# Splitting the q, k, up and down projections of a six-layer transformer stack into 32-column products

## What was changed

Each q, k, up and down product is written as four products, one for each 32 columns of its stationary operand (for the up products 32, 32, 32 and 18). They write 32 partitions of the output bank each and read the same moving operand. The semaphore is raised by the last of the four. Nothing else changes.

```diff
+def by_columns(nc, out, weights, moving, start=True, stop=True):
+    count = weights.shape[-1]
+    for lo in range(0, count, 32):
+        hi = min(lo + 32, count)
+        last = nc.tensor.matmul(out[lo:hi], weights[:, lo:hi], moving, start=start, stop=stop)
+    return last
...
                 for i in (1, 0):
-                    nc.tensor.matmul(banks[:, i, :], xs[0][:], wqk[:, i * INNER:i * INNER + C],
-                                     start=True, stop=True).then_inc(S["qk"], 1)
+                    by_columns(nc, banks[:, i, :], xs[0][:], wqk[:, i * INNER:i * INNER + C]).then_inc(S["qk"], 1)
...
                     for vg in range(2):
-                        last = nc.tensor.matmul(banks[0:MC, pair[vg], :], w1[:, 2 * m + vg, :], nm[k],
-                                                start=True, stop=True)
+                        last = by_columns(nc, banks[0:MC, pair[vg], :], w1[:, 2 * m + vg, :], nm[k])
                     last.then_inc(M["up"], 1)
...
-                        last = nc.tensor.matmul(banks[:, DOWN[k], :], w2[:, m, :], hid[k][m],
-                                                start=(m == 0), stop=(m == MG - 1))
+                        last = by_columns(nc, banks[:, DOWN[k], :], w2[:, m, :], hid[k][m], m == 0, m == MG - 1)
...
                     def project(i):
-                        nc.tensor.matmul(banks[:, i, :], x[:], wqk[:, i * INNER + hh * C:i * INNER + (hh + 1) * C],
-                                         start=True, stop=True).then_inc(S["qk"], 1)
+                        by_columns(nc, banks[:, i, :], x[:], wqk[:, i * INNER + hh * C:i * INNER + (hh + 1) * C]).then_inc(S["qk"], 1)
```

## The computation

```python
for i in range(DEPTH):                                   # DEPTH = 6
    x = attn_layer(shift_tokens(x), Wqkv[i], q_scale[i], k_scale[i], Wo[i]) + x
    x = ffn_layer(shift_tokens(x), ln_g[i], ln_b[i], W1[i], b1[i], W2[i], b2[i]) + x

def attn_layer(x, Wqkv, qs, ksc, Wo):                    # 16 heads of 64, windows of 32
    q, k, v = split(x @ Wqkv, 3)                         # 128 -> 3 * 1024
    q, k = l2norm(q) * qs, l2norm(k) * ksc               # then rotary on both
    return local_attention(q, k, v) @ Wo                 # keys: own window and the one before

def ffn_layer(x, g, bln, W1, b1, W2, b2):
    a, gate = split(layernorm(x, g, bln) @ W1 + b1, 2)   # 128 -> 2 * 341
    return a * gelu(gate) @ W2 + b2                      # 341 -> 128
```

## Baseline

| what | value |
|---|---|
| time, median of 3 runs (range) | 3769.0 us (3768.25 to 3772.03) |
| the profiled execution: time, span | 3771.24 us, 3769.4 us |
| TensorE matmuls (PE), busy | 3680.9 us, 98% of the span |
| TensorE weight loads (PEld), busy | 2340.5 us, 62% |
| VectorE, ScalarE, GpSimd, busy | 84%, 75%, 68% |
| q and k projections in the steps (line 1360) | 812.6 us, 1512 matmul records |
| up products (line 1339), down products (line 1348) | 266.6 us with 576 records, 137.8 us with 288 records |
| granted TensorE clock, mean | 0.998 of full speed |

### Its profile

The page is one execution under the profiler, slowest core; times in us unless marked ns, Lnnn a source line. Parts: engine busy times, 40 slices in busy tenths (PEclk is TensorE's granted clock), DMA queues, the critical chain, the costliest instruction groups (busy, mean ns, idle before and its releaser), DMA issues.

```text
span 3769.4 us, 154793 instructions
## 1 busy us (share of the span) xinstructions
PE 3680.9 (98%) x61511; PEld 2340.5 (62%) x61527; DVE 3166.7 (84%) x5396; ACT 2833.4 (75%) x6448; POOL 2546.8 (68%) x2454
## 2 busy tenths in 40 slices
PE   8999999999999999999999999999999999999999
PEld 5666666666656666556666466666466665566664
DVE  6886668999879999779999689998699997799996
ACT  7885768888758888568888488887488885688883
POOL 4552347888648888558888378887378885588882
PEclk9999999999999999999999999999999999999999
DMA  2000000000000000000000000000000000000000
GB/s 81 0 0 1 0 1 1 0 6 0 1 24 1 5 1 0 24 2 0 6 0 1 24 2 0 6 0 1 24 1 0 6 0 24 2 0 6 0 0 23
DMA packets 11813, 25.71 MB, mean 7 GB/s; under 512 B 2268, under 2 KB 6536, under 8 KB 10896
## 3 DMA queue, kind: packets, MB, share of 16 engines
q1 hardware_dynamic: 11664, 23.59, 1.8%
HBM read 21.49 MB, written 2.10 MB: 6 GB/s over the span
## 4 chain that ended last, share of the span: by engine, by line
PE 82%; ACT 1%; issue 1%; DVE 1%; POOL 1%; ACTq 0%; DVEq 0%
PE banks L1379 20%; PE banks L1360 19%; PE banks L1418 9%; PE banks L1368 9%; PE banks L1437 8%; PE banks L1339 7%; PE banks L1392 5%; PE banks L1348 3%; POOL w_t L1238 1%; PE banks L1327 1%; PE banks L1470 1%; DVE w_t L1608 1%; PE banks L1319 0%; PE banks L1268 0%; DVE w_ss L1648 0%
## 5 line engine op out<-in xcount | busy, mean ns | idle before, releaser
L1222 POOL TENSOR_TENSOR w_t<-w_t 128x512 f32<-128x512 f32 x768 | 979.7, 1285 | 370.0 <-DVE w_t L1608 275.8
L1608 DVE TENSOR_TENSOR w_t<-banks,w_tab 128x512 f32<-128x512 f32 x1512 | 944.1, 685 | 199.1 <-ACT w_sq L1762 192.3
L1238 POOL TENSOR_TENSOR w_t<-w_t,w_rn 128x512 f32<-128x512 f32 x768 | 785.7, 1044 | 258.3 <-ACT w_rn L1804 250.6
L1379 PE MATMUL banks<-w_vo,w_xs 128*32 128x256 f32 x12096 | 810.2, 384 | 8.0 <-issue 0.2
L1360 PE MATMUL banks<-w_qk,w_xs 128*128 128x512 f32 x1512 | 812.6, 619 | 1.8 <-issue 1.7
L1368 PEld LDWEIGHTS banks<-ident,w_t 128*128 128x128 f32 x3072 | 381.4, 140 | 418.9 <-issue 408.0
L1755 ACT ACTIVATE w_us<-banks 128x512 f32<-128x512 f32 x756 | 450.0, 595 | 168.2 <-PE banks L1379 163.5
L1379 PEld LDWEIGHTS banks<-w_vo,w_xs 128*32 128x32 f32 x12096 | 345.4, 109 | 232.5 <-issue 121.1
L1368 PE MATMUL banks<-ident,w_t 128*128 128x128 f32 x3072 | 461.3, 273 | 14.2 <-POOL w_t L1238 11.6
L1648 DVE TENSOR_REDUCE w_ss<-w_sq 128x16 f32<-128x1024 f32 x378 | 457.5, 1210 | 0.0
L1418 PE MATMUL banks<-w_us,w_prT 128*32 128x128 f32 x10752 | 420.5, 273 | 7.2 <-issue 5.8
(11 more groups left out here) (226 smaller groups left out, 5964.8 us busy)
## 6 DMA issues: line engine op xcount, KB each, us to landing
w_qk<-w_qk_in SPq DMA_DIRECT2D x6, 1024.0 KB, 4.8
w_v<-w_v_in SPq DMA_DIRECT2D x6, 512.0 KB, 5.7
w_o<-w_o_in SPq DMA_DIRECT2D x6, 512.0 KB, 6.4
m_w<-m_w_in SPq DMA_DIRECT2D x6, 342.0 KB
xT<-x_in SPq DMA_DIRECT2D x4, 512.0 KB, 5.9
out<-kept SPq DMA_DIRECT2D x8, 256.0 KB, 2.0
m_w<-m_w_in SPq DMA_DIRECT2D x6, 171.0 KB
r_tab<-r_tab_in SPq DMA_DIRECT2D x1, 512.0 KB
```

The costliest lines, as they stand in the source:

```text
L1222: nc.gpsimd.tensor_tensor(v1, v1, v2[:, :, ::-1, :], ALU.add).then_inc(S["added"], 1)
L1238: nc.gpsimd.tensor_tensor(v1, v1, rn[j % 2][:, i * HALF:(i + 1) * HALF].unsqueeze(2) .broadcast_to([P, HALF, WD]), ALU.mult).then_inc(S["n ...
L1379: last = nc.tensor.matmul(banks[WIN * g:WIN * (g + 1), 2, lo:lo + 2 * P], x[:, WIN * w:WIN * (w + 1)], wvo[:, first:first + 2, :].rearrang ...
L1608: nc.vector.tensor_tensor(dst[j % 2][:, i * C:(i + 1) * C].rearrange("p (h d) -> p h d", d=WD), src, tab[:, 2 * t + cs, i * WD:(i + 1) * W ...
```

## A guess before measuring

The prediction took TensorE to bound the kernel throughout; about 150 us from the q projections in 378 steps and about 35 us from the MLP gave about +180 us, so 3945 us, between 3850 and 4060.

## On the chip

Change in run time: +3.0%.

| what | before | after |
|---|---|---|
| time, median of 4 runs each (range) | 3768.6 us (3766.9 to 3772.0) | 3881.3 us (3877.9 to 3883.0) |
| ratio, 95% interval | 1 | 1.0297, 1.0279 to 1.0315 |
| profiled span | 3769.4 us | 3876.0 us |
| PE busy | 3680.9 us, 98% | 3781.4 us, 98% |
| PEld busy | 2340.5 us | 2158.4 us |

The account below looks back on a forecast made before the run.

Parts of the forecast that it names:

- its 180 us: Whole kernel: the sum of all terms, about +180 us, slower with a chance of 0.92.
- TensorE bounds the kernel: Whole span: TensorE is busy for 98%, so whatever its sequence gains or loses in a step moves the end.
- the stream itself costs the same: Split products: four column groups run side by side, so passing the columns should cost the same as over the full array.
- full after full is free: TensorE, full-array products in a row: no switch cost; four transposes take 0.44 us ahead of the q projection.
- a switch in costs 0.09 us: From full array to column groups: four transposes ahead of the values take 0.53 us, not 0.44, so 0.09 a switch.
- a switch back 0.16 to 0.26: From groups to full array: 0.16 us, or 0.26 together with the slower first full product after it.
- four products would start staggered: Split q projection: up to 0.2 us more a step if its four products start staggered.
- some 0.4 was predicted: Split q projection between transposes: 0.09 plus 0.16 to 0.26, up to 0.2 for stagger; about 150 us over 378 steps.
- the rival of the prediction: Group weights load under running transposes, middle switches vanish, a 0.26 us switch goes in 378 steps: about 3670 us; faster: chance 0.05.
- the k projection comes out about even: Attention step: k's switch back moves from ahead of it to behind it, about nothing, between -0.1 and +0.05 us.
- the other engines have slack: DVE, ACT and POOL have slack, so none of TensorE's added time is given back there.
- 48 chunks of the MLP at 0.7 us, 35 us: MLP: each of 48 chunks gets two pairs of switches, some 0.7 us, about 35 us in all.

## Review

### Why the kernel became slower, and by less than predicted

**The main cause: each change of TensorE between the full array and column groups costs, and the change put two more of them in every attention step and four into every chunk of the MLP's loop.** The prediction named this cause and the direction; its 180 us were 113 in the event, 3881 us where 3945 were predicted, within the range of 3850 to 4060. That the time fell into the range owes something to its width: the terms that cost were all too large. The proof of the cause is in the neighbours. The q projection stands between full-array transposes; split alone it cost 98 us. The k projection stands between column groups and transposes; split alone, with as many added products, it cost 5 us. And q split into two products of 64 columns, with a third of the added records, cost 96 us. Added records do cost something: with the values' products halved, which adds 32 records a step and no change of width, the steps in which TensorE waits for no other engine grew by 0.11 us, 0.003 a record. At that price the 6 records that a projection gains are worth 0.02 us.

**That TensorE bounds the kernel and that the stream itself costs the same: right, but for one wait (below).** In the MLP a run of four up products takes 3.45 us split where it took 3.44 whole: four groups of 32 columns run side by side at the full array's rate.

**That full after full is free, that a switch in costs 0.09 us and a switch back 0.16 to 0.26: right. That four products would start staggered, for up to 0.2 us more: wrong.** Splitting q added 0.09 us ahead of it, 0.14 within it and 0.05 to the transposes behind it. The last two are the switch back, 0.19; together it is 0.28 us where some 0.4 was predicted. The four groups start within 0.02 us of each other, since the first passes of all four run ahead of the second ones; no run shows the stagger of 0.2 us. On the way back the first product after the switch waits for its own weight load: a transpose's record is then 0.33 us long in place of 0.27, a projection's 0.70 in place of 0.59. The upper bound of 0.26 carried the projection's 0.10 over to transposes. Here the 378 steps make 107 us.

The trace shows what is lost. Among products of the same shape the next weight load starts under the running product: 0.11 us ahead of its matmul for the q projection before. Across a change of shape it starts with its matmul, 0.20 us behind the start of the last transpose, which itself holds the array for 0.11. So the rival of the prediction, in which group weights load under the running transposes and the switches vanish (3670 us), did not come about. The Trainium skill, TensorEngine Tiling (Array Packing), under Key Properties, says that changing the tiling mode drains TensorE, and that different tiles can load weights and multiply in parallel. Both agree with these traces: 0.09 us at the boundary, and four groups that start within 0.02.

**That the k projection comes out about even, between -0.1 and +0.05 us: right.** Its switch moved from ahead of it to behind it: 0.10 us less from the start of the stage ahead to its end, 0.05 more in the transposes behind, so some -0.05 us a step of TensorE's own time.

**That the other engines have slack, so that nothing is given back: wrong.** In half of the steps, those that do not transpose a finished result, TensorE already waited 0.11 us for GpSimd, which weights the probabilities that are transposed next. With TensorE slower by 0.24 us a step, that wait went away, so these steps grew from 7.094 to 7.220 us only, the others from 7.089 to 7.327. Over some 186 steps that took 20 us off the loss. The same wait swallowed in those steps what splitting k alone gained, and it went away too when only the values' products were halved: those steps did not grow then, the others by 0.11 us. The list of waits does not hold it: the record of the transposes ahead runs on through the array for some 0.16 us after its last column, and shorter waits lie under it. Only the distance between starts, 0.52 us for four transposes that take 0.44 elsewhere, betrays it.

**48 chunks of the MLP at 0.7 us, 35 us: mis-sized in both factors.** The loop holds 6 of a layer's 8 chunks, so 36; the first two are transposed within the attention's last steps. And two pairs of switches cost 0.57 us: a chunk went from 8.60 to 9.17. That makes 20 us. Split alone, the MLP's products cost 34 us, of which 21 lie in the MLP stages.

**The sum as the runs give it.** q: +107 us. k: -0.05 us in 378 steps, -19. The vanished wait: -20. MLP: +20. That is 88 of the 107 us by which the profiled executions differ (the medians differ by 113). Of the rest, 8 us are waits of TensorE that no other engine releases and that end 1 to 2 us after a packet of instructions has landed (19.1 us in place of 10.9); that TensorE waits there for its own instructions is read from this timing, and no run tests it. The other 11 were not found singly. Part of that lies in each layer's first and last steps, which have no steady order to compare.

The parts do not add up either: q, k and MLP split one at a time cost 98, 5 and 34 us, 137 together against 113. The waits behind instruction packets make most of the difference: they grew by 7, 10 and 12 us in the three runs, 30 together, and by 8 in the whole change. So much of each small result is not the products' own.

### What to carry to other kernels

Before splitting a full-array product into column groups, look at its neighbours on TensorE: with groups on one side, as the k projection has, the change of width only moves, and between full-array products it adds a loss on either side, here 0.28 to 0.30 us a pair whether in four groups or two. It bought nothing here, where the products already fill 114 or 128 columns, so the thing to count is boundaries, not products. And read waits of a bottleneck engine also from the distances between starts, since a wait shorter than the tail of a record, here 0.16 us, has no row of its own, and takes up gains and losses of its size, here 0.11 us in half of the steps.

### What was not expected of the hardware

The kernel writes the split products one after the other, each of two passes, but the four groups start their first passes within 0.02 us and their second passes together, 0.45 us later: the second pass of the first product does not hold up the product behind it. In which order the compiled program holds the eight is not shown. A weight load that cannot hide costs a transpose 0.05 us (its record is 0.33 us long in place of 0.27) and a 128-column projection 0.10 (0.70 in place of 0.59). And kernels that differ in the products of one stage differ by 1 to 11 us in TensorE's waits without a releaser (18.1 us before, 19.5 with q in two products, 28.9 with the MLP's products alone split), in parts that were not edited. That is as large as some effects that one would like to measure; all but some 7 us of these waits end 1 to 2 us after a packet of instructions has landed.
